# Value and sum products of both halves ahead of the feature product

### What does this kernel compute?

```python
x = x + tanh(g_xattn[0]) * xattn(ctx, ctx, layernorm(x))   # 16 batches, 256 rows, 256 wide; 120 context rows
x = x + tanh(g_ffn[0]) * ffn(layernorm(x))                 # 16 experts, chosen by a Sinkhorn router

def xattn(values, keys, query):                            # 16 heads of 16
    v, k, q = (feature_map(z) for z in (values, keys, query))   # concat(exp(z W + b), exp(-(z W + b))): 32 a head
    scores = einsum("nqhd,nkhd->nhqk", q, k) / sqrt(256)
    attn = softmax(scores)
    out = einsum("nhql,nlhd->nqhd", attn, v)
    return out.reshape(N, S, 512) @ fc_w.T + fc_b

def sinkhorn(t):                                           # 6 times, on the router's logits
    t = t - logsumexp(t, axis=-2)
    t = t - logsumexp(t, axis=-1)
```

### Which lines change?

A visit did values and sums of the first half, then (in quarters that have it) the feature product, then values and sums of the second half. It now does the values of both halves, then the sums of both halves, then the feature product. The step back_to_e of the Sinkhorn rounds stays behind the values and now stands ahead of the sums. The wait on recip_done moves from the values to the sums. ScalarE's order changes likewise: the copy of the values first, then the round's exponential and logarithm, then the copy of the features.

```diff
--- before.py
+++ after.py
@@ -792,13 +792,13 @@
                         if there(i - 3):
                             take_x2(i - 3, 0)
                     if c == 1:
-                        if there(i + 2):
-                            take_features(i + 2, 0)
+                        if there(i - 1):
+                            take_values(i - 1, 1)
                         if phase == 0:
                             route_exp(0, n)
                             route_log(0, n)
-                        if there(i - 1):
-                            take_values(i - 1, 1)
+                        if there(i + 2):
+                            take_features(i + 2, 0)
                     if c == 2:
                         if there(i + 2):
                             take_features(i + 2, 1)
@@ -809,13 +809,13 @@
                         if there(i - 3):
                             take_x2(i - 3, 1)
                     if c == 3:
-                        if there(i + 2):
-                            take_features(i + 2, 3)
+                        if there(i):
+                            take_values(i, 0)
                         if phase == 0:
                             route_exp(0, n)
                             route_log(0, n)
-                        if there(i):
-                            take_values(i, 0)
+                        if there(i + 2):
+                            take_features(i + 2, 3)
 
             exponents(B - 1, 3)
             for step, part, b in window_steps():
@@ -1004,30 +1004,32 @@
                     ins = pe.transpose(bank_b[0:KC, g * P:g * P + P], feat[b % NF][:, g, N:], ident[:, :])
                 ins.then_inc(b_filled, 1)
 
-            def values(b, h, half):
-                g = 2 * h + half
-                if half == 0:
-                    pe.wait_ge(exp_done, 2 * (4 * b + 2 * h + 2))
-                    pe.wait_ge(v_emptied, V_USE["values", h, b])
-                    pe.wait_ge(b_emptied, B_USE["v", 0, b] + 1)
-                    if h == 0:
-                        pe.wait_ge(sums_made, T * G + 1)
-                        if b >= 1:
-                            pe.wait_ge(recip_done, b)
-                for j in range(HG):
-                    rows = slice(EXP * j, EXP * j + EXP)
-                    ins = pe.matmul(value_ps[rows, half * N:half * N + N], v[b % 2][:, g * P + EXP * j:g * P + EXP * j + EXP],
-                                    probT[h][:, j, half * N:half * N + N], start=True, stop=True)
-                if half == 1:
-                    ins.then_inc(v_filled, 1)
-                for t in range(T):
+            def values(b, h):
+                pe.wait_ge(exp_done, 2 * (4 * b + 2 * h + 2))
+                pe.wait_ge(v_emptied, V_USE["values", h, b])
+                pe.wait_ge(b_emptied, B_USE["v", 0, b] + 1)
+                for half in range(2):
+                    g = 2 * h + half
                     for j in range(HG):
                         rows = slice(EXP * j, EXP * j + EXP)
-                        ins = pe.matmul(sum_ps[rows, 0:P], sum_into[:, T * g + t, :],
-                                        probT[h][:, j, half * N + t * P:half * N + t * P + P],
-                                        start=(g == 0 and t == 0), stop=(g == G - 1 and t == T - 1))
-                if half == 1:
-                    ins.then_inc(valued, 1)
+                        ins = pe.matmul(value_ps[rows, half * N:half * N + N], v[b % 2][:, g * P + EXP * j:g * P + EXP * j + EXP],
+                                        probT[h][:, j, half * N:half * N + N], start=True, stop=True)
+                ins.then_inc(v_filled, 1)
+
+            def sums(b, h):
+                if h == 0:
+                    pe.wait_ge(sums_made, T * G + 1)
+                    if b >= 1:
+                        pe.wait_ge(recip_done, b)
+                for half in range(2):
+                    g = 2 * h + half
+                    for t in range(T):
+                        for j in range(HG):
+                            rows = slice(EXP * j, EXP * j + EXP)
+                            ins = pe.matmul(sum_ps[rows, 0:P], sum_into[:, T * g + t, :],
+                                            probT[h][:, j, half * N + t * P:half * N + t * P + P],
+                                            start=(g == 0 and t == 0), stop=(g == G - 1 and t == T - 1))
+                ins.then_inc(valued, 1)
 
             def project(b, t):
                 bank, filled, emptied, use = rows_bank("fc", b, t)
@@ -1100,14 +1102,14 @@
                         turn_x2(i - 3, 0)
                     if c == 1:
                         if there(i - 1):
-                            values(i - 1, 1, 0)
+                            values(i - 1, 1)
                         back_to_e(i, c)
+                        if there(i - 1):
+                            sums(i - 1, 1)
                         if there(i + 2):
                             features(i + 2, 0)
                         if i in (-1, 0):
                             warm_up(5)
-                        if there(i - 1):
-                            values(i - 1, 1, 1)
                         if there(i - 3):
                             route(i - 3, 0)
                     if c == 2:
@@ -1123,14 +1125,14 @@
                             turn_x2(i - 3, 1)
                     if c == 3:
                         if there(i):
-                            values(i, 0, 0)
+                            values(i, 0)
                         back_to_e(i, c)
+                        if there(i):
+                            sums(i, 0)
                         if there(i + 2):
                             features(i + 2, 3)
                         if i == -1:
                             warm_up(5)
-                        if there(i):
-                            values(i, 0, 1)
                         if there(i - 3):
                             route(i - 3, 1)
 
@@ -1143,8 +1145,8 @@
                 elif step == "x2T":
                     turn_x2(b, part)
                 elif step == "values":
-                    for half in range(2):
-                        values(b, part, half)
+                    values(b, part)
+                    sums(b, part)
                 elif step == "logits":
                     route(b, part)
                 elif step == "turn":
```

### Where does the old version spend its time?

One profiled execution on the slowest core, in us unless ns is written; L12 is line 12 of the kernel. 1 busy time (PEld: TensorE's weight loads), 2 busy tenths in 40 slices (PEclk: granted clock), 3 DMA queues, 4 the chain that ended last, 5 costly groups with the idle time before them and its releaser, 6 DMA issues.

```text
span 1129.8 us, 23978 instructions
## 1 busy us (share of the span) xinstructions
PE 1086.9 (96%) x9224; PEld 944.9 (84%) x9224; DVE 551.3 (49%) x1049; ACT 710.9 (63%) x1303; POOL 665.1 (59%) x665
## 2 busy tenths in 40 slices
PE   8999999999989879999999999999999999999996
PEld 7777777777777668888999999999999999999996
DVE  5556565678755655545534333433344333343332
ACT  4565656566534757777766666666666666666654
POOL 3234444443454846586787777757677577666744
PEclk9999999999999989999999999999999999999999
DMA  3122222211343324355554444444444345443423
GB/s 93 33 74 75 91 77 81 82 49 50 105 146 105 112 74 98 96 94 102 107 103 104 90 93 94 99 89 93 90 97 101 84 94 93 95 98 85 87 32 37
DMA packets 110320, 98.92 MB, mean 88 GB/s; under 512 B 12800, under 2 KB 104064, under 8 KB 110208
## 3 DMA queue, kind: packets, MB, share of 16 engines
q1 hardware_dynamic: 85632, 63.82, 19.2%
q0 software_dynamic: 24576, 33.57, 18.3%
HBM read 71.92 MB, written 25.43 MB: 86 GB/s over the span
## 4 chain that ended last, share of the span: by engine, by line
PE 55%; issue 3%; DVE 1%; ACT 1%; POOL 1%; POOLq 0%; ACTq 0%
PE ex_hidden_ps L1773 25%; PE out_ps L1781 14%; PE first_bank L1781 14%; PE ex_xT_ps L1759 2%; DVE h_lo L1737 1%; POOL out_x L1653 1%; ACT h_hi L1702 0%; ACT hidden L1694 0%; POOL w_lo L1634 0%; POOLq L1574 0%; ACT hidden L1697 0%; ACT o_rows L1685 0%; ACT w_hi L1674 0%; DVE o_sum L1730 0%; ACT ex_x_hi L1678 0%
## 5 line engine op out<-in xcount | busy, mean ns | idle before, releaser
L1737 DVE TENSOR_TENSOR h_lo<-hidden,h_hi 128x512 fp32r<-128x512 f32 x248 | 219.4, 887 | 408.1 <-ACT h_hi L1702 408.0
L1694 ACT ACTIVATE hidden<-ex_hidden_ps,consts 128x512 f32<-128x512 f32 x224 | 154.0, 687 | 179.6 <-PE ex_hidden_ps L1773 177.9
L1634 POOL TENSOR_TENSOR w_lo<-w_in,w_hi 128x512 fp32r<-128x512 f32 x120 | 172.1, 1453 | 142.6 <-ACT w_hi L1674 142.2
L1653 POOL DMA_INDIRECT out_x<-o_rows,slot_row x128 | 210.0, 1640 | 52.1 <-issue 32.9
L1773 PE MATMUL ex_hidden_ps<-ex_x_hi,w_hi 128*128 128x512 f32 x448 | 180.7, 403 | 1.6 <-PEq L178 1.6
L1773 PE MATMUL ex_hidden_ps<-ex_x_lo,w_hi 128*128 128x512 f32 x448 | 177.0, 395 | 0.0
L1773 PE MATMUL ex_hidden_ps<-ex_x_hi,w_lo 128*128 128x512 f32 x448 | 175.1, 391 | 0.0
L1702 ACT ACTIVATE h_hi<-hidden 128x512 fp32r<-128x512 f32 x248 | 157.0, 633 | 23.6 <-ACT hidden L1694 1.5
L1781 PE MATMUL out_ps<-w_hi,h_hi 128*128 128x256 f32 x512 | 144.8, 283 | 2.2 <-DVE h_lo L1737 1.2
L1781 PE MATMUL out_ps<-w_hi,h_lo 128*128 128x256 f32 x512 | 144.7, 283 | 0.0
L1781 PE MATMUL out_ps<-w_lo,h_hi 128*128 128x256 f32 x512 | 144.6, 282 | 0.0
(11 more groups left out here) (216 smaller groups left out, 2278.4 us busy)
## 6 DMA issues: line engine op xcount, KB each, us to landing
w_in<-in_w SPq DMA_DIRECT2D x272, 128.0 KB, 2.3
recip_rows<-slot_index_scratch SPq DMA_DIRECT2D x64, 128.0 KB, 2.7
x_in<-in_x SPq DMA_DIRECT2D x16, 256.0 KB, 2.8
x_scratch<-x SPq DMA_DIRECT2D x32, 128.0 KB, 1.7
out_x<-x_out SPq DMA_DIRECT2D x16, 256.0 KB, 2.2
x_rows<-x_scratch,slot_row POOLq DMA_INDIRECT x128, 2.8
recip_rows<-in_w SPq DMA_DIRECT2D x16, 128.0 KB, 2.3
b<-in_b SPq DMA_DIRECT2D x16, 128.0 KB, 3.2
```

What stands on the lines that cost most here:

```text
L1634: pool.tensor_tensor(w_lo[e % 2][:, m, :], w_in[m % W_RING][:, :], w_hi[e % 2][:, m, :].bitcast(F32), ALU.subtract).then_inc(w_done, 1)
L1653: pool.indirect_dma_start(out=dram["out"], out_offset=bass.IndirectOffsetOnAxis(ap=slot_row[:, e, TS * h + t:TS * h + t + 1], axis=0), in_ ...
L1694: act.activation(hidden[q % 2][:, :], hidden_ps[f % 2][:, :], ACT.Gelu_apprx_tanh, bias=consts[:, e, m:m + 1]).then_inc(gelu_done, 1)
L1737: dve.tensor_tensor(h_lo[q % 4][:, :], hidden[q % 2][:, :], h_hi[q % 4][:, :].bitcast(F32), ALU.subtract).then_inc(h_done, 1)
```

### How fast was the old version?

| | |
|---|---|
| time, median of 3 runs | 1130.74 us (1130.58 to 1131.14) |
| the profiled execution | time 1131.64 us, span 1129.8 us |
| PE busy | 1086.9 us (96%) |
| ACT busy | 710.9 us (63%) |
| POOL busy | 665.1 us (59%) |
| DVE busy | 551.3 us (49%) |

### What did the forecast say?

The prediction took TensorE to bound the kernel up to about 300 us. Losses of 4, 3.5 and 5 us, given as 12 us in sum and shaded a little, led to 1142 us, range 1135 to 1148.

### Faster or slower?

The kernel now needs 0.95% more time.

The changed kernel takes 1143.16 us (median of 5 runs, 1139.64 to 1145.51), against 1131.14 us for the kernel before in 5 runs beside it (1130.58 to 1135.73). The ratio of the times, taken over all of these runs and not from the two medians, is 1.0095, with a 95% interval of 1.0074 to 1.0117: it became slower, by 12.0 us in the medians and 10.8 us in the means. The profiled execution took 1144.39 us, its span is 1142.5 us.

A forecast was written before the change was run, and what follows sets the result against it.

The forecast's parts named there:

- TensorE bounds the attention, so a wait there moves the end: Up to about 300 us: TensorE's gains or waits move the end almost one to one, since the experts follow.
- Fewer switches between narrow and full products let the router product start about 0.2 us earlier, which is the gain: In visits: two switches go, the router product starts about 0.2 us earlier; some 6 us over 27 visits.
- The transpose waits for the feature copy and starts some 3.45 us into an ordinary visit: Ordinary visits: transpose of maxima starts at 3.45 instead of 3.19 us; 0.25 us lost in each of 16, 4 us.
- Without a router product to fill the gap, five visits lose 3.5 us: First five visits, no router product: about 0.7 us lost in each, 3.5 us.
- In visits with a routing round the copy comes after the round's logarithm, 0.8 us each, 5 us for six: Six routing-round visits: ScalarE copies features after exponential and logarithm; up to 1.2 us lost, 0.8 on average, 5 us.
- The three losses: Predicted waits: 4 us in 16 ordinary visits, 3.5 us in the first five, 5 us in six with a round.

The follow-up runs named there:

- the kernel with the halves in turn: Against the changed kernel: values and sums half by half as in the kernel before, feature product still last; 1144.66 us, ratio 1.0129 to the kernel before.

### Why was the prediction right?

The main cause of the measured 12 us is a wait on a shared bank. The feature product was moved to the end of each visit, right ahead of the transpose of maxima, which writes the same PSUM bank, bank_a. TensorE now stands still until ScalarE has copied the features out: 27 waits, 15.6 us in the trace of the changed kernel, and no such wait in the kernel before. With the transposes that follow quarter 1 put into another bank, and nothing else changed, the kernel took 1133.16 us instead of 1143.16, and 14 waits, all after quarter 3, were left.

- *TensorE bounds the attention, so a wait there moves the end.* It held. From the third to the 31st transpose the changed kernel needed 12.62 us more, and the measured medians differ by 12.0 us; over the changed kernel and four variants of it that stretch and the time went together (+1.6, +3.7, +12.6, +13.1 and +14.8 us there, +2.0, +4.5, +12.0, +13.5 and +16.9 us in the medians).
- *Fewer switches between narrow and full products let the router product start about 0.2 us earlier, which is the gain.* The start held: 2.50 us into the visit, against 2.72 us before. The gain was sized too small: where the transpose didn't have to wait, it started 2.85 us into the visit against 3.19 us before, a gain of 0.34 us, as it also followed the router product sooner (0.36 us against 0.47 us). It came with the place of the features: with both halves grouped and the features between values and sums, the visit took 3.19 us, as before. Part of it is the step from the last feature matmul to what follows: 0.26 us to the narrow value products before (159.31 to the first row below), 0.17 us to the full-sized router product now. The Trainium skill, "TensorEngine Tiling (Array Packing)", section "Key Properties", says that changing the tiling mode drains TensorE; the trace is in line with it, by those 0.09 us.

```profile
159.57 0.64 PE L1019 MATMUL value_ps<-probT,v 120*32 120x256 f32 x8
...
160.57 0.62 PE L1056 MATMUL bank_b<-router_w,x2T 128*128 128x16 f32 x4
```

- *The transpose waits for the feature copy and starts some 3.45 us into an ordinary visit.* It started at 3.42 us: the last feature matmul at 2.33 us (2.32 forecast), the copy's end at 3.36, and 0.06 us to the transpose. Sixteen such visits lost 3.99 us; 4 us were forecast. The Trainium skill, "PSUM — Partial Sum Buffer", section "PSUM bank collisions raise a hardware error", tells authors to guard PSUM by bank and quadrant with semaphores, not by address. The kernel's counter of bank_a does that by the bank, and this is the wait seen here; the two products share columns too (128 of the features' 376), so the transpose would overwrite features that ScalarE had not yet taken.
- *Without a router product to fill the gap, five visits lose 3.5 us.* They lost 3.42 us.
- *In visits with a routing round the copy comes after the round's logarithm, 0.8 us each, 5 us for six.* The total held, 5.41 us, but not its parts. Five of the six visits lost 0.3 to 1.2 us each; one took 11.91 us where the same visit took 10.05 us before. At its start a wait of 1.37 us was followed by a granted clock of 0.50, the lower level of 1.2 GHz, for some 3.5 us. With the features between values and sums the wait at this place was 1.03 us, the clock stayed at 1.00, and that visit took 10.33 us. The slow clock so cost about 1.6 us, and the waits of all six about 5.4 - 1.6 = 3.8 us, or 0.63 us each. A term sized too large and a cost not foreseen made up for each other, which is luck. The three losses add up to 12.5 us, which the prediction called 12.

The copy's place behind the round is not a free choice. With ScalarE copying the features ahead of the round's exponential and logarithm, the waits on the copy fell to 0.41 us each, but the kernel took 1148.12 us: VectorE waited up to 1.85 us for the exponential, took the logits late, and TensorE waited up to 1.68 us for their bank, behind which the granted clock fell to 0.50 once more.

With the sums back behind the features, so that their 1 us of work covers the copy, the kernel took 1135.72 us. The six waits in visits with a round were left, 5.0 us in all; these visits took 63.13 us against 59.33 us in the kernel before, which is 3.8 us of the 4.5 us by which it remained slower. None of the four variants was faster than the kernel before.

### What carries over to other kernels?

When a product moves to a later place on a busy TensorE, look at who writes its output bank next. What counts is the distance from the product's last matmul to that write, against the copy that must lie between (here 1.03 us from the start of the last matmul to the end of the copy). Work that needs another bank should stand in this distance. A step of the copying engine that waits for a third engine lengthens it where it stands ahead of the copy, but putting the copy first need not help: here it made the kernel slower still, since the other steps have waiters too.

### What did the runs show of the hardware that was not expected?

A wait of TensorE can cost more than its length. After 1.37 us (1.38 us in the kernel with the halves in turn, at the same place, and 1.68 us in the one with ScalarE's copy ahead of the round) the granted clock fell from 1.00 to 0.50 for three to four us; after waits of 1.03 to 1.07 us and of 1.27 us elsewhere it stayed at 1.00. The length of the last wait alone does not settle it: from 18 to 20 us the clock was at 0.50 in three of the six traces, with no wait of TensorE listed after 15.1 us, and at 1.00 in the other three, which had the same last wait of 0.90 us. What decides it stays open. The Trainium skill, "TensorE: Matmul & The Clock Gate", section "What's actually happening", says that the clock is gated by how busy the array has been, and has these two levels; the two levels are what the rows show, and in the three falls behind waits a stretch in which TensorE stood still came first.

The wait as the trace lists it was also smaller than what it cost: 0.41 us in an ordinary visit, while the same visit without it, in the same execution, was 0.57 us shorter. The router products have a row of 0.51 us, and the idle time is counted from its end (167.41 + 0.51 + 0.41 = 168.33). Without the wait the transpose started 0.36 us after the start of those products, before their row ends.
